# A query's squares summed on GpSimd, and four more one-hot columns on ScalarE, in the last stage of a vision network

## The diff under test

ScalarE squares all 512 columns of a query in one operation, without a sum. GpSimd adds the 64 squares of each head by halves in six steps (`sum_q`), and ScalarE's rough root (`root_q`) waits for that; it now stands behind the copy of the expert numbers. ScalarE makes the low one-hots 16 to 31 and VectorE 0 to 15. VectorE's sum of the scatter's two parts and the softmax sum (`add_up`, `total`) stand behind the first maxima of `best` and no longer ahead of them.

```diff
--- before.py
+++ after.py
@@ -1270,7 +1270,7 @@
     HC = H // CH * SLOTS
     F = CH * P
     LO, HI = 32, 4
-    BY_ACT = (20, 32)
+    BY_ACT = (16, 32)
     SPLIT = 2
     UPSCALE = 4096.0
     G, TG = 4, 32
@@ -1307,7 +1307,7 @@
         ps_s, ps_w, ps_o, ps_wT = ps[:, 3:5, :], ps[:, 5, 0:TG * HI * SPLIT], ps[:, 5, 256:256 + P], ps[0:HC, 6, 0:F]
         ps_in, ps_k = ps[:, 7, :], ps[:, 7, 0:4 * PK]
         S = ctx.enter_context(semaphores(nc, "pr_", """k_step k_norm k_root k_ready k_T k_blk x_in xr_in x_var x_rstd x_norm x_T x_Tc
-             q_mm q_sq q_rough q_rstd q_norm q_T q_Tc q_sqT sims norms n_max n_rough n_rstd s_ready s_taken sv_ready si_ready sif_ready svs_ready one_ready
+             q_mm q_sq q_sum h_half q_rough q_rstd q_norm q_T q_Tc q_sqT sims norms n_max n_rough n_rstd s_ready s_taken sv_ready si_ready sif_ready svs_ready one_ready
              cand_ready candi_ready cand_exp ranked fi_masked fi_ready cm_ready best_exp w_masked w_add w_sum w_ready fi_T w_T fi_c w_part lo_ready hi_ready apart_step hots_act onehots
              scat wE_ready inner gelu g_ready out_mm o_ready stored f_step t_step h_step a_step1 a_step2 p_step0 p_step1 p_step2 w_step w_whole whole"""))
         HEAD, LOOP, LAST = -2, 2, 62
@@ -1398,6 +1398,14 @@
                     st.link(nc.gpsimd.tensor_tensor(rstd[:, :], xvar[:, :], mhalf[:, :], ALU.pow))
                     nc.gpsimd.tensor_tensor(xshift[:, :], xshift[:, :], rstd[:, :], ALU.mult).then_inc(S["x_rstd"], 1)
 
+                def sum_q(t):
+                    pool.wait_ge(S["q_sq"], t + 1)
+                    st = Steps(pool, S["h_half"], 5 * t)
+                    part = qs[:, :].rearrange("p (h c) -> p h c", h=H)
+                    for n in (32, 16, 8, 4, 2):
+                        st.link(nc.gpsimd.tensor_tensor(part[:, :, 0:n], part[:, :, 0:n], part[:, :, n:2 * n], ALU.add))
+                    nc.gpsimd.tensor_tensor(hvar[:, :], part[:, :, 0], part[:, :, 1], ALU.add).then_inc(S["q_sum"], 1)
+
                 def root_q(t):
                     refine(t, 1, S["q_rough"], hrstd[:, :], hln[:, :], hvar[:, :], 1.0 / QD, EPS, S["q_rstd"])
 
@@ -1474,6 +1482,7 @@
                         experts(i - 1)
                         weights(i - 1)
                     if has(i, 1):
+                        sum_q(i + 1)
                         root_q(i + 1)
                     if has(i, 0):
                         root_n(i)
@@ -1623,11 +1632,11 @@
 
                 def squares(t):
                     a.wait_ge(S["q_mm"], t + 1)
-                    for h in range(H):
-                        last = nc.scalar.activation(qs[:, h * QD:(h + 1) * QD], ps_q[:, h * QD:(h + 1) * QD], ACT.Square,
-                                                    accum_out=hvar[:, h:h + 1])
-                    last.then_inc(S["q_sq"], 1)
-                    a.wait_ge(S["q_sq"], t + 1)
+                    after(a, S["q_sum"], t)
+                    nc.scalar.activation(qs[:, :], ps_q, ACT.Square).then_inc(S["q_sq"], 1)
+
+                def root_q(t):
+                    a.wait_ge(S["q_sum"], t + 1)
                     rsqrt(hrstd[:, :], hln[:, :], hvar[:, :], 1, t, eps[:, 0:1], 1.0 / QD).then_inc(S["q_rough"], 1)
 
                 def scale_q(t):
@@ -1712,6 +1721,8 @@
                         root_n(i)
                     if has(i, -1):
                         move_i(i - 1)
+                    if has(i, 1):
+                        root_q(i + 1)
                     if has(i, 1):
                         scale_q(i + 1)
                         move_q(i + 1)
@@ -1783,6 +1794,12 @@
                     after(v, S["n_rstd"], t)
                     nc.vector.tensor_scalar(nsum[:, :], ps_n, 1e-24, None, ALU.max).then_inc(S["n_max"], 1)
 
+                def sums_of(i):
+                    if has(i, -2):
+                        add_up(i - 2)
+                    if has(i, -1):
+                        total(i - 1)
+
                 def best(t):
                     st = Steps(v, S["t_step"], PT * t)
                     v.wait_ge(S["s_ready"], t + 1)
@@ -1792,6 +1809,7 @@
                     for r in range(R):
                         last = nc.vector.max(sv[:, r, 0:8], s[:, r, :])
                     st.mark(last)
+                    sums_of(t)
                     if has(t, 2):
                         norm_x(t + 2)
                     st.wait()
@@ -1874,16 +1892,14 @@
                     nc.vector.tensor_reduce(wE[:, :, :], ps_w.rearrange("p (t a b) -> p t a b", a=HI, b=SPLIT), AX.X, ALU.add).then_inc(S["wE_ready"], 1)
 
                 def body(i):
-                    if has(i, -2):
-                        add_up(i - 2)
-                    if has(i, -1):
-                        total(i - 1)
                     if has(i, 0):
                         best(i)
-                    elif has(i, 2):
-                        norm_x(i + 2)
-                    elif has(i, -1):
-                        parts(i - 1)
+                    else:
+                        sums_of(i)
+                        if has(i, 2):
+                            norm_x(i + 2)
+                        elif has(i, -1):
+                            parts(i - 1)
                     if has(i, -1):
                         hots(i - 1)
                     if has(i, 0):
```

## The program it belongs to

```python
x -> patch embedding -> attention + mixture -> attention      # the first 2.5 stages of the network, not touched
q = (hidden @ Wq.T + bq).reshape(b, s, 8, 64)                  # last stage, per token
q = (q - mean(q)) / sqrt(mean((q - mean(q)) ** 2) + 1e-5) * ln_g + ln_b      # per head of 64
s0 = l2norm(q[..., :32]) @ l2norm(keys0).T ;  s1 = l2norm(q[..., 32:]) @ l2norm(keys1).T   # 64 scores each
sc0, ix0 = top_k(s0, 16) ;  sc1, ix1 = top_k(s1, 16)
cs = all sums sc0 + sc1 ;   ci = all sums ix0 + ix1
fs, pos = top_k(cs, 16) ;   fi = ci[pos] ;   w = softmax(fs)
inner = hidden . expert_down[fi] ;  out = sum(gelu(inner) * w * expert_up[fi])
h = hidden + out
```

## The kernel as it stood

| what | before |
|---|---|
| median of 3 runs | 3285.49 us (3272.75 to 3286.26) |
| profiled execution | 3270.82 us; its span 3269.2 us, mean granted TensorE clock 0.691 |
| busy, share of the span | PE 66%, VectorE 74%, ScalarE 53%, GpSimd 53% |
| busy tenths of VectorE in the last 22 of 40 slices (the last stage) | 9 in all, but 7 in the last |
| 20 low one-hots of one tile on VectorE (L1863) | 2.79 us |
| VectorE's idle time before L1853 (expert numbers, waits for ScalarE's L1662), all tiles | 33.5 us in 56 waits |
| ScalarE, squares of one head (L1627) | 8 operations with 8 reads of the sum: 2381.48 to 2383.24 us, by the chain of waits |
| ScalarE, Copy of 128x512 from PSUM (L1652) | 0.61 us each, two in 1.11 us |

### Its profile

One profiled execution on the slowest core, in us unless ns is written; L12 is line 12 of the kernel. 1 busy time (PEld: TensorE's weight loads), 2 busy tenths in 40 slices (PEclk: granted clock), 3 DMA queues, 4 the chain that ended last, 5 costly groups with the idle time before them and its releaser, 6 DMA issues.

```text
span 3269.2 us, 86921 instructions
## 1 busy us (share of the span) xinstructions
PE 2174.0 (66%) x25369; PEld 1675.5 (51%) x25369; DVE 2427.3 (74%) x17683; ACT 1722.3 (53%) x4914; POOL 1736.5 (53%) x4274
## 2 busy tenths in 40 slices
PE   8997788577998166653566666566666665666664
PEld 3443677466787154442455554445545444554443
DVE  0001988668122177775999999999999999999997
ACT  0001333221222155553677777777777777777774
POOL 0001544323766466663666666666566666666664
PEclk9998866697899566665566666666666666656665
DMA  8772222321344111110000000000000000000000
GB/s 342 308 281 110 75 69 68 67 70 57 99 83 73 19 33 34 34 34 19 7 7 8 8 8 7 7 7 7 7 8 8 8 7 7 7 7 7 9 8 8
DMA packets 166744, 166.40 MB, mean 51 GB/s; under 512 B 42729, under 2 KB 151891, under 8 KB 162573
## 3 DMA queue, kind: packets, MB, share of 16 engines
q1 hardware_dynamic: 147124, 147.86, 13.7%
q0 software_dynamic: 16480, 15.76, 2.7%
q10 hardware_dynamic: 3064, 1.86, 0.2%
HBM read 130.21 MB, written 35.18 MB: 51 GB/s over the span
## 4 chain that ended last, share of the span: by engine, by line
DVE 28%; PE 16%; ACT 6%; issue 2%; POOL 1%; ACTq 0%; POOLq 0%; DVEq 0%
PE pr_ps L1562 7%; DVE pr_sw L1804 6%; DVE pr_si L1814 6%; DVE pr_oh_lo L1863 5%; DVE pr_sv L1809 4%; PE pr_ps L1514 4%; PE pr_ps L1571 4%; ACT pr_qs L1627 3%; DVE pr_w_hi L1867 2%; DVE pr_oh_hi L1861 1%; PE pr_ps L1515 1%; ACT pr_fi L1662 1%; DVE pr_w L1865 1%; ACT pr_hln L1614 1%; ACT pr_xT L1622 1%
## 5 line engine op out<-in xcount | busy, mean ns | idle before, releaser
L1562 PE MATMUL pr_ps<-pr_w_hi,pr_oh_lo 128*32 128x8 f16 x16640 | 269.0, 205 | 241.4 <-DVE pr_w_hi L1867 225.8
L1562 PEld LDWEIGHTS pr_ps<-pr_w_hi,pr_oh_lo 128*32 128x32 f16 x16640 | 262.6, 159 | 254.6 <-DVE pr_w_hi L1867 243.6
L1686 ACT ACTIVATE pr_apart<-pr_lo,pr_minus 128x256 f16<-128x256 uint16 x780 | 317.3, 495 | 0.0
L1521 PE MATMUL pr_ps<-of_ident,pr_q 128*128 128x128 f32 x260 | 72.3, 434 | 358.3 <-ACT pr_q L1636 358.3
L148 PE MATMUL em_ps<-em_x,em_w 128*128 128x512 f32 x576 | 252.4, 596 | 8.9 <-DMA em_x<-in_x_main 8.9
L1529 PE MATMUL pr_ps<-pr_kblk,pr_qT 128*128 128x256 f32 x520 | 225.4, 609 | 29.6 <-ACT pr_qT L1642 29.6
L1521 PEld LDWEIGHTS pr_ps<-of_ident,pr_q 128*128 128x128 f32 x260 | 46.5, 217 | 381.7 <-issue 350.3
L186 DVE SCALAR_TENSOR_TENSOR em_tokT<-em_ps,em_bias,em_pos 128x512 f32<-128x512 f32 x16 | 12.0, 750 | 259.7 <-PE em_ps L137 251.9
L1814 DVE FIND_INDEX8 pr_si<-pr_sv,pr_sw 128x8 uint32<-128x64 f32 x1040 | 203.4, 219 | 0.0
L1800 DVE FIND_INDEX8 pr_si<-pr_sv,pr_s 128x8 uint32<-128x64 f32 x1040 | 203.4, 218 | 0.0
L1804 DVE MATCH_REPLACE8 pr_sw<-pr_sv,pr_s 128x64 f32<-128x64 f32 x1040 | 202.4, 204 | 0.0
(11 more groups left out here) (333 smaller groups left out, 7425.5 us busy)
## 6 DMA issues: line engine op xcount, KB each, us to landing
em_x<-in_x_main SPq DMA_DIRECT2D x16, 2560.0 KB, 13.5
em_x<-in_x_main SPq DMA_DIRECT2D x16, 1536.0 KB, 6.9
mx_w_e<-in_w_ffn SPq DMA_DIRECT2D x16, 578.0 KB, 4.2
a_x<-h SPq DMA_DIRECT2D x64, 130.0 KB
a_xr<-h SPq DMA_DIRECT2D x64, 130.0 KB
h<-a_h SPq DMA_DIRECT2D x64, 130.0 KB
em_x<-in_x_main SPq DMA_DIRECT2D x16, 512.0 KB, 3.7
h<-em_tok POOLq DMA_DIRECT2D x16, 260.0 KB, 10.0
```

The source lines that it names most:

```text
L1562: last = nc.tensor.matmul(ps_w[g * 32:(g + 1) * 32, u * HI * SPLIT:(u + 1) * HI * SPLIT], oh_lo[:, :, c], w_hi[:, :, :, c].rearrange("p a ...
L1686: last = nc.scalar.activation(apart[:, e - e0, :], lo[:, :], ACT.Abs, bias=minus[:, e:e + 1])
```

## Forecast, written ahead of the run

The prediction took a loop through ScalarE, 25.48 us of a 26.26 us turn, to become the bound: plus 2.55 and 1.2 it is 29.2 us, 3.0 us more over 62 to 64 turns, about 185 us; expected 3470 us, 3425 to 3510.

## On the chip

The kernel now needs 6.7% more time.

The changed kernel took 3494.86 us, the median of 4 runs (3488.77 to 3505.24), beside 3281.76 us for the kernel before in the same comparison: a ratio of 1.0665, 95% interval 1.0646 to 1.0685, or 213 us more. The profiled execution took 3505.24 us, its span 3503.6 us.

The account below looks back on a forecast made before the run.

Parts of the forecast that it names:

- ScalarE's ring: Last stage: loop from scatter through inner products, query, squares and scaling to ScalarE's last one-hot, 25.48 us of a 26.26 us turn.
- the slack was 0.78 us: Last stage: the 25.48 us loop had only 0.78 us to spare in a turn of 26.26 us.
- the four one-hots cost 2.55 us of the ring: ScalarE's one-hots: four more Abs add 1.63 us, and the Relu grows by a third, 0.92 us.
- the query's scaling would start 5.1 us behind the squares: Wide square 0.65, GpSimd's six additions about 2.4, rough root 0.6, refinement 1.4: 5.1 us against 3.88, 1.2 more.
- The sum: Last-stage loop: 25.48 + 2.55 + 1.2 = 29.2 us, 3.0 us over the old turn; 62 to 64 turns give about 185 us.
- VectorE's saving and the moved sums would bring nothing: VectorE: four comparisons (4 x 0.14 us) and the expert-number wait become idle time, waiting for scores and scatter; no cost.
- The other side: ScalarE's part is shorter, scatter still waits for VectorE: turn falls 0.56 + 0.6 us to 25.1; chance of over 0.5% faster 0.05.

## Review

### Why the prediction was right, and which terms were mis-sized

**The main cause.** ScalarE's in-order list is part of a ring (query, squares, root, scaling, copies, one-hots and output copy on ScalarE, then scatter, inner products and next query on TensorE) that had only about 0.4 us to spare in a turn of 26.1 us, and two parts of the change lengthen that ring. From squares to squares a turn grew from 26.12 to 29.59 us, 3.47 us in each of some 62 turns, which makes about the 213 us. The four one-hots moved to ScalarE alone cost 111 us (3392.4 beside 3281.4 us), the squares with GpSimd's sum, together with the two moved sums, cost 109 us (3390.4 us), and the moved sums alone nothing (3276.1 us; put back in the changed kernel, 3497.2 us). That 111 and 109 come near 213 in sum is a coincidence: by this ring the second should be 1.45 - 0.41 = 1.04 us a turn, some 65 us, and the rest of it has a cause of its own, told below. With four of GpSimd's six additions left out the changed kernel took 3358.9 us.

**That ScalarE's ring was nearly as long as a turn, and would take the lead.** Right. The scatter on TensorE waited 225.8 us for VectorE's weighted one-hots before; now it waits 328.2 us for ScalarE and but once (10.3 us, for the last tile) for VectorE, which is done 4.4 us earlier (16.03 beside 20.47 us from the squares).

**That the slack was 0.78 us.** Too large: this is the step that was mis-sized most. The path was taken to end at ScalarE's last one-hot, but the scatter also waits for the copy of the output, which ScalarE does directly behind. These are that copy and VectorE's weighted one-hots in one turn of the kernel before, whose scatter starts at 2398.42.

```profile
2397.55 0.26 ACT L1699 ACTIVATE pr_o<-pr_ps 128x128 f32<-128x128 f32 x1
```

```profile
2396.94 1.43 DVE L1867 TENSOR_TENSOR pr_w_hi<-pr_w,pr_oh_hi 128x512 f16<-128x512 f16 x4
```

By the means that copy ended at 16.43 us, and it takes 0.14 us more until the scatter starts, as the turn after shows (20.33 to 20.47). So the scatter could have started at 16.57 in place of 16.98: a slack of 0.41 us.

**That the four one-hots cost 2.55 us of the ring.** Measured: 2.45 us, 1.59 for the Abs (6.47 beside 4.88) and 0.86 for the Relu.

**That the query's scaling would start 5.1 us behind the squares, 1.2 us later.** It starts 5.40 us behind, 1.45 us later. The six additions with their waits took 2.71 us (0.67 to 3.38), not 2.4: the first, 128x256 on one tile, takes 0.72 us and not the 0.62 us of the row that it was priced by. With four of them left out the scaling came 2.11 us earlier and the turn fell by 2.26 us, 0.15 of it on TensorE, so all of their length counts.

**The sum.** 1.45 + 2.45 - 0.41 = 3.49 us a turn, beside 3.0 forecast. At 29.6 us a turn the time is 3495 us, within the range but 25 us over the likeliest value. The mis-sized terms are the slack (0.37 us too much) and the delay of the scaling (0.25 us too little); the one-hots' 0.10 us too much gave a little of it back.

**That VectorE's saving and the moved sums would bring nothing.** Right in the outcome: the sums made no difference in either kernel (3276.1 beside 3281.4 us, 3497.2 beside 3494.9). Where VectorE would idle was read wrong in part. It was to wait for the scores and for the scatter; it idles 4.8 us in all where the scores are waited for, 59.7 us for the scatter, and 112.6 us ahead of the statistics of x, for which by the program it needs the load of x, which is issued when ScalarE has normalized the x of the tile before. Nor is there a saving in its busy time: that went from 25.3 to 25.9 us a turn with four comparisons less, and the four products behind them alone took 1.94 us in place of 1.43 (the last section tells of that).

**The other side, 3210 us at turns of 25.1 us,** would have needed the scatter to go on waiting for VectorE. In no kernel with sixteen one-hots on ScalarE did it: even with only the split changed it waited 357.3 us for ScalarE.

**What was not foreseen** is that the two halves are not independent. By ScalarE's ring alone, putting the one-hots back in the changed kernel should leave a turn of 29.59 - 2.45 = 27.14 us; it left 27.98 us. There a second ring was the longer one, VectorE's ranking and nearly all of GpSimd's list, and it had no idle time where the two engines hand over: 5.42 us from the start of the ranking to GpSimd's expert numbers, 22.52 us to the end of the next candidates, 0.04 us to the next ranking. GpSimd came to the sum 1.61 us behind the squares' start, as its weights were late, and VectorE waited 1.15 us a turn for its candidates. In the changed kernel GpSimd idles 1.80 us a turn ahead of the sum and starts it 0.67 us behind the squares' start: the slower turn gives it the time.

**What made the second ring so long** are two things: the six additions, 2.61 us there, and VectorE's comparisons, which hold GpSimd up. A GpSimd operation is held some 3 us long 50 times in the 51 turns, 3.09 us a turn, where in the kernel before it was 6 times. By subtraction, an estimate, the ring would be 24.9 us without the holds and 25.4 without the additions, under ScalarE's 27.1 either way, so that it takes both. With four of the additions left out as well the turn was 26.13 us and the time 3267.6 us: VectorE's list was full, with 25.66 us of work, and GpSimd was held in 21 of 51 turns. No run took away the holds alone, so the split between the two stays an estimate.

### What to carry to other kernels

In a software pipeline of in-order engines, list for every engine the operations between what it gets from a neighbour and what it hands back, and add them up to the ring: an engine that was 53% busy had 0.4 us to spare in a turn of 26. Before work is moved to such an engine, look for the last instruction that the fullest engine's partner waits for, including the small ones behind the big ones, such as an output copy that the scatter waits for only because both use one PSUM bank. Replacing eight short operations with sums (1.75 us) by one wide one (0.60 us) and six dependent additions on another engine (2.7 us) saves ScalarE time and lengthens the path; what counts is latency where the result is waited for. And a shorter ring can take over: once the one-hots were put back, a second one that the changed kernel doesn't show set a turn of 27.98 us, where the first alone would have given 27.14.

### What the runs showed of the hardware

**GpSimd stands still while VectorE compares.** With the one-hots shared as before and the sum on GpSimd, a power of one column, 0.57 us long elsewhere, took 3.73 us when it started at 2503.95; it ended at 2507.68, with VectorE's run of 4 and 20 comparisons. GpSimd's timeline has been shown; this is VectorE's.

```profile
2504.32 0.62 DVE L1879 TENSOR_SCALAR pr_oh_hi<-pr_hi 128x256 f16<-128x256 uint16 x4
2504.85 2.79 DVE L1881 TENSOR_SCALAR pr_oh_lo<-pr_lo 128x256 f16<-128x256 uint16 x20
```

In the next turn it was a 128x1 product that was caught:

```profile
2532.56 3.17 POOL L1399 TENSOR_TENSOR pr_xshift<-pr_xshift,pr_rstd 128x1 f32<-128x1 f32 x1
```

The power of that turn, which ended ahead of the comparisons, had taken 0.57 us. In the other direction VectorE's four products for `w_hi` took 2.36 us while GpSimd made candidates, and 1.43 us in the kernel before. The Trainium skill, "SBUF — State Buffer", section "Who interferes with whom", says that VectorE and GpSimd share a pair of SBUF ports as an exclusive lock, that `tensor_scalar` can enter the modes that take it, and that a `tensor_tensor` with both inputs in SBUF contends with GpSimd's reads. The trace agrees, with 3.73 us in place of 0.57 and 2.36 in place of 1.43. It also shows that the hold lasts over a whole run of comparisons and not only over one, and that it catches an operation whose row starts 0.37 us ahead of the first of them. How often it strikes depends on what GpSimd is at when VectorE compares: in the middle 51 turns 6 times in the kernel before, never with only the split of the one-hots changed, 31 times in the changed kernel and 50 times in the kernel of these rows. So delaying GpSimd's work into the stretch of VectorE's comparisons costs more than the delay.

**The mean clock of the stage says little of TensorE's part of the ring.** The mean granted clock was 0.62 of full speed between 1700 and 3100 us before, 0.58 after and 0.67 with the additions cut, while the time from the scatter's start to the next squares was 9.14, 9.12 and 8.97 us. In that part of the turn the granted clock was near its lower level, 1.2 GHz, in all three (0.52, 0.51 and 0.53); the rest of the turn had the difference, with 0.67, 0.61 and 0.75. Where the part had some of the higher level it was shorter: in the changed kernel 34 of 51 turns stayed at 0.50 throughout and took 9.28 us, the other 17 took 8.78. The 256 scatter steps took 4.12 us in all of them. One turn of the changed kernel, from squares to scatter and from scatter to squares; the last figures are the clock, the DMA share and GB/s.

```profile
2504.21:2524.69 20.48, 7.02 (x36) 5.57 (x34) 19.37 (x163) 15.43 (x36) 15.89 (x44) 0.67 0.00 0
2524.69:2533.44 8.75, 8.38 (x270) 6.85 (x270) 5.97 (x53) 5.49 (x9) 5.70 (x15) 0.54 0.08 22
```
